# A graph block on one core: the projection weights' load moved behind the first normalization, and three low parts moved from GpSimd to VectorE

## The edit

The two loads of weights and bias move, on ScalarE's queue, from the start to behind the first chunk's normalization and the second chunk's root. ScalarE's copy of the transposed weights moves from behind the first chunk to behind the second. The low parts of tiles 22, 23 and 24 are computed on VectorE; GpSimd keeps tiles 12 to 21. A table store waits for the counts of both engines.

```diff
-POOL_CHUNK = 4
+POOL_LOW = range(12, 22)
...
             for c, (lo, hi) in enumerate(CHUNKS):
-                if c < POOL_CHUNK:
-                    sp.wait_ge(lo_done, hi)
-                else:
-                    sp.wait_ge(pool_lo_done, hi - CHUNKS[POOL_CHUNK][0])
+                by_pool_too = sum(i < hi for i in POOL_LOW)
+                sp.wait_ge(lo_done, hi - by_pool_too)
+                wait_past(sp, pool_lo_done, by_pool_too)
...
-            for i in range(CHUNKS[POOL_CHUNK][0], TILES):
+            for i in POOL_LOW:
                 pool.wait_ge(hi_done, i + 1)
...
-            act.dma_start(wqkv, w_qkv.rearrange("(a p) n -> p a n", p=P)).then_inc(weights_in, 16)
-            act.dma_start(bqkv[0:PARTS, :], b_qkv.rearrange("(a n) -> a n", a=1).broadcast_to([PARTS, 3 * C]))\
-              .then_inc(weights_in, 16)
             act.wait_ge(edges_padded, 1)
...
                 normalize(c)
                 if c == 0:
                     deviation(1)
-                if c == 0:
+                    act.dma_start(wqkv, w_qkv.rearrange("(a p) n -> p a n", p=P)).then_inc(weights_in, 16)
+                    act.dma_start(bqkv[0:PARTS, :], b_qkv.rearrange("(a n) -> a n", a=1).broadcast_to([PARTS, 3 * C]))\
+                      .then_inc(weights_in, 16)
+                if c == 1:
                     act.wait_ge(wkv_turned, 1)
...
             def low_parts(c):
-                for i in range(*CHUNKS[c]):
+                for i in [i for i in range(*CHUNKS[c]) if i not in POOL_LOW]:
                     dve.wait_ge(hi_done, i + 1)
...
-                if 0 < c <= POOL_CHUNK:
+                if 0 < c:
                     low_parts(c - 1)
...
                 if c == 6:
                     take_keys()
+            low_parts(len(CHUNKS) - 1)
```

## The computation

```python
xn = _layernorm(x, axis=-1)
x = x + gnn(xn, stack([src, dst]), edge_type_4) + mix(xn[None])[0]     # both read xn
x = x + ffn(_layernorm(x, axis=-1)[None])[0]
# gnn: for each of 4 relations, gather xn[src], sum it by dst over 50000 edges, divide by counts
# mix: qkv = (xn @ w_qkv + b_qkv), heads of 32; k and v are normalized, kv = k^T v, out = q @ kv
```

## The kernel as it stood

| what | value |
|---|---|
| time, median of 3 (lowest to highest) | 611.24 us (610.34 to 613.02) |
| profiled execution: its own time, span | 611.36 us, 609.5 us |
| busy: PE, DVE, ACT, POOL | 540.3, 467.4, 255.1, 413.4 us |
| chain that ended last, by engine | PE 73%, DVE 14%, the rest 3% or less each |
| 13 to 38 us: PE, DVE, ACT, POOL busy | 9.28, 20.25, 20.38, 14.27 of 25 us |
| 50 to 130 us: PE, DVE, ACT, POOL busy | 77.46, 66.83, 30.99, 60.81 of 80 us |
| ScalarE's last fp16 part (tile 24) | 39.23 to 39.65 us |
| GpSimd's wait for the table ahead of the first gather | 4.3 us |

### One profiled run, no edit

The page is one execution under the profiler, slowest core; times in us unless marked ns, Lnnn a source line. Parts: engine busy times, 40 slices in busy tenths (PEclk is TensorE's granted clock), DMA queues, the critical chain, the costliest instruction groups (busy, mean ns, idle before and its releaser), DMA issues.

```text
span 609.5 us, 14500 instructions
## 1 busy us (share of the span) xinstructions
PE 540.3 (89%) x4515; PEld 465.2 (76%) x4516; DVE 467.4 (77%) x1885; ACT 255.1 (42%) x694; POOL 413.4 (68%) x450
## 2 busy tenths in 40 slices
PE   4347999979999889999999889999997999999960
PEld 3324666658999768999999779999996999998850
DVE  4945988876567488878777888888889888778766
ACT  3863543325776524333343333333332334343321
POOL 8557777775777777777777777777777777750005
PEclk9658999986999989999999999999998999999995
DMA  9547678783555644444444444444444444440006
GB/s 240 157 128 195 176 201 265 209 266 96 155 156 167 181 145 131 130 131 130 132 131 131 131 129 137 143 126 136 138 131 131 131 131 130 131 122 18 2 1 210
DMA packets 58777, 87.30 MB, mean 143 GB/s; under 512 B 13310, under 2 KB 45581, under 8 KB 58702
## 3 DMA queue, kind: packets, MB, share of 16 engines
q0 software_dynamic: 18816, 51.41, 30.1%
q1 hardware_dynamic: 38864, 33.38, 18.5%
q10 hardware_dynamic: 1022, 1.59, 0.9%
HBM read 70.33 MB, written 16.00 MB: 142 GB/s over the span
## 4 chain that ended last, share of the span: by engine, by line
PE 73%; DVE 14%; issue 3%; DMA 3%; ACT 3%; DVEq 2%; SPq 1%; POOL 1%; POOLq 0%
PE bank L1573 14%; PE bank L1554 13%; PE bank L1586 13%; PE bank L1358 9%; PE bank L1422 4%; PE bank L1496 3%; PE bank L1506 3%; PE bank L1544 3%; PE bank L1362 2%; PE bank L1336 2%; PE bank L1430 2%; DMA acc<-in_x 2%; DVE node_w L1323 2%; DVE onehot L930 1%; DVE acc L990 1%
## 5 line engine op out<-in xcount | busy, mean ns | idle before, releaser
L529 POOL DMA_INDIRECT rows<-table,src_t x392 | 376.6, 961 | 127.8 <-issue 101.7
L1358 PEld LDWEIGHTS bank<-onehot,rows 128*128 128x128 f16 x1568 | 87.0, 99 | 41.6 <-issue 34.0
L1358 PE MATMUL bank<-onehot,rows 128*128 128x96 f16 x1568 | 98.2, 207 | 17.2 <-DVE onehot L930 5.8
L943 DVE TENSOR_TENSOR acc<-bank,acc 128x192 f32 x196 | 69.3, 354 | 46.4 <-PE bank L1362 42.5
L1554 PE MATMUL bank<-node_w,acc 128*125 128x256 f32 x400 | 97.1, 387 | 0.0
L1573 PE MATMUL bank<-ctmp,node_w 128*128 128x125 f32 x800 | 95.7, 278 | 0.3
L930 DVE TENSOR_SCALAR onehot<-keyrow,key_t 128x96 f16<-128x96 f16 x392 | 85.2, 273 | 10.8 <-issue 3.1
L1573 PEld LDWEIGHTS bank<-ctmp,node_w 128*128 128x128 f32 x800 | 91.4, 192 | 1.3 <-ACT ctmp L724 1.1
L1586 PE MATMUL bank<-node_w,work 128*125 128x256 f32 x400 | 90.9, 379 | 0.0
L1554 PEld LDWEIGHTS bank<-node_w,acc 128*125 128x125 f32 x400 | 74.1, 190 | 10.6
L1586 PEld LDWEIGHTS bank<-node_w,work 128*125 128x125 f32 x400 | 73.0, 188 | 9.8
(11 more groups left out here) (241 smaller groups left out, 780.2 us busy)
## 6 DMA issues: line engine op xcount, KB each, us to landing
rows<-table,src_t POOLq DMA_INDIRECT x392
xt_d<-acc SPq DMA_DIRECT2D x25, 125.0 KB
work<-xt_d SPq DMA_DIRECT2D x25, 125.0 KB
work<-xn_d SPq DMA_DIRECT2D x24, 128.0 KB
work<-base_d SPq DMA_DIRECT2D x24, 128.0 KB
xn_d<-acc SPq DMA_DIRECT2D x25, 112.0 KB
base_d<-work SPq DMA_DIRECT2D x25, 112.0 KB
out<-node_w SPq DMA_DIRECT2D x5, 560.0 KB
```

What stands on the lines that cost most here:

```text
L529: return pool.indirect_dma_start(into, None, table, bass.IndirectOffsetOnAxis(ap=idx, axis=0))
L943: dve.tensor_tensor(acc4[:, :, :, ds(col, NODES)], sums, acc4[:, :, :, ds(col, NODES)], ALU.add)
L1358: pe.matmul(bank[b][:, h * WIN:(h + 1) * WIN], rows_k[k][:, part * C + h * P:part * C + (h + 1) * P], hot_k[k], start=k == 0 and part == 0 ...
```

## Measured

Slower: a run takes 1.3% more time than it did.

The changed kernel takes 618.96 us (median of 6 runs, 618.14 to 619.65), the kernel before in the same runs 610.86 us (median of 6). The ratio is 1.0131, with a 95% interval of 1.0111 to 1.0150: slower by about 8.1 us. The profiled execution took 619.65 us, with a span of 617.9 us; TensorE's busy time is nearly what it was (541.0 us against 540.3 us), so the time went into waiting.

A forecast was written before the change was run, and what follows sets the result against it. The prediction took the chain of waits before the first gather as the bound: 2.2 us later from the weights' wait, less 1.1 given back, put the gathers about 1.1 us later, turning 611.24 into 612.3 us, range 609.2 to 615.0.

The forecast's parts named there:

- the landing near 15.5: Weights, issued on ScalarE near 9.1 instead of 0.80, land near 15.5 us; 6.4 us had passed from issue to first transpose.
- strongest way to slower: Weights land only with the whole of x, near 20; ScalarE idles until the transposes are through; 616.5 us; slower 0.12.
- The prediction's sum: Before the first gather: 2.2 us later through the wait, less 1.1 given back, so gathers start about 1.1 us later.
- The low parts gave back: GpSimd's last three low parts go to VectorE: 0.9 us less before the gathers, to 1.2 with stores less crowded.
- ScalarE would idle for the weights: Ahead of the third chunk's normalization ScalarE idles some 5 us, starting near 20.2 instead of 18.03.
- later VectorE steps wait for them too: VectorE steps behind also wait for the weights, so everything behind ScalarE's wait comes about 2.2 us later.
- The statistics of the third chunk did start sooner: Without 963 KB ahead of x, the statistics that waited until 13.19 should start some 3 us sooner.
- the forecast's own two ends: End of the last low parts: 40.83 on GpSimd before, 40.0 with the last three on VectorE.
- a shift of the first gather reaches the end nearly one to one: From 50 to 130 us TensorE is busy 77.46 of 80 us, so the first gather's shift nearly all reaches the end.

## Looking back

### Why the prediction was wrong

The forecast was 612.3 us, no change, with a range of 609.2 to 615.0; measured were 618.96 us against 610.86 us.

**The main cause of the measured outcome.** The weights and the bias, issued at 8.9 to 9.3 us instead of 0.8 to 1.3, landed at 20.8 us instead of 7.2, and what hangs on them stands in the fixed order of ScalarE and VectorE ahead of the normalization of the later chunks. With the two loads alone put back at the start, the kernel took 610.86 us against 618.96 us with them late, which is the whole loss.

**The step that failed: the landing near 15.5.** The prediction took the 6.4 us that had passed from issue to first use at the start of the kernel, and added it to the later issue at 9.1. From issue to first use 11.95 us passed there. At the start x was only being issued, and the weights' first packet moved 1.6 us behind the issue. At 9 us most of x had been issued, and the first packet moved 5.7 us behind the issue, at 14.55; from 12.75 to 14.5 us ScalarE's queue moved nothing and SyncE's 0.39 MB. Once it moved, the load took 5.5 us instead of 4.0. With 13 of x's 25 tiles issued behind the weights, the first packet moved 1.2 us behind the issue and the weights landed at 15.9. What was added was a duration measured with little issued ahead, to an issue with most of x ahead. Why x on the other queue keeps an issued load from starting is not shown. The Trainium skill, in "DMA: Bandwidth & Descriptors", section "Queues, rings and completion order", says that each transfer engine takes turns among the queues it has work for, a packet at a time. The trace agrees from 15 to 18 us (234 packets of ScalarE's queue against 236 of SyncE's); in other stretches it shows no such turns (183 against 570 from 9 to 12 us, and 241 against 72 from 3 to 5 us in the kernel before).

**The outcome was named, and priced too small.** The prediction's strongest way to slower was a landing near 20, with 616.5 us and a chance of 0.12 for slower. That is nearly what came: the weights landed at 20.8, and the last of x behind them, at 23.0 by its semaphore in the trace. The price was 2.5 us too low. The prediction's sum goes by ScalarE's start on the third chunk. That start moved from 18.03 to 25.32, which is 7.29 us, some 0.7 more than a landing at 20 gives by its sum. The copy of the bias on VectorE, which holds the sixth chunk's statistics, moved from 25.20 to 33.08, which is 7.88 us, and ScalarE's last fp16 part from 39.65 to 47.52, 7.87 us: 0.6 more. The low parts gave back 0.3 less than forecast, and 1.0 lies behind the first gather.

**The path: said in half.** The prediction said that ScalarE would idle for the weights, and that later VectorE steps wait for them too. The second half is what decides. With ScalarE's two copies moved one chunk later, its wait for the transposes fell from 10.06 to 4.28 us and the time stayed at 618.58 us, because VectorE's copy of the bias still came at 32.98 and held the statistics. With VectorE's bias steps one chunk later as well, and the landing as late as ever, the kernel took 613.64 us. Late data cost here through the order of instructions, and removing the wait on ScalarE moved it to VectorE. VectorE's steps alone were not moved.

**What held.** The statistics of the third chunk did start sooner without the weights ahead (9.82 instead of 13.19, 3.4 us where 3 were forecast), and that gain was spent in the wait. The low parts gave back about what was forecast: from ScalarE's last fp16 part to the first gather there passed 4.68 us instead of 5.47, 0.8 us against a forecast 0.9 to 1.2 (the forecast's own two ends, 40.83 and 40.0, give 0.83). That a shift of the first gather reaches the end nearly one to one held roughly: the gather moved by 7.08 us and the median by 8.1 us. The last microsecond is not settled; in the profiled execution of the changed kernel TensorE also waited on a gather of 6.20 us that was issued at 95.77.

**The copy's new place is not free either.** With the loads at the start and the rest of the change kept, TensorE idled 8.49 us ahead of the centering and then took 5.22 us for it instead of 2.94, and ScalarE waited for it. ScalarE's last fp16 part ended 1.2 us later than before and the low parts gave 0.75 us back, so the time did not change (610.86 us against 611.02 us). The prediction had no term for this.

### What to carry to other kernels

A load's time from issue to landing belongs to the stretch that it was measured in: before a load is moved later, read from the trace what its queue and the others have been given by then, and ask when its first packet will move, not only how long it moves. When data come later, follow every engine's fixed order to each step that depends on them and to what stands behind that step; a long wait (here ScalarE's 10.06 us) need not be the one that sets the end. A gain of 3 us ahead of such a chain is worth nothing if the chain then waits longer for what was moved.

### What the runs showed of the hardware that was not expected

Two queues on the same 16 transfer engines shared them very differently from stretch to stretch. From 15 to 18 us in the changed kernel they were equal by packets and not by bytes: ScalarE's queue moved 234 packets of 3 KB beside 236 of 1 KB on SyncE's, 0.70 MB against 0.23. In the kernel before, from 3 to 5 us, it was 241 packets against 72. And an issued load can stand still: in the changed kernel, from 12.75 to 14.5 us, ScalarE's queue moved no packet, though the weights had been issued at 8.87 and the last packet of the edges ahead of them had gone.

The 24 centering matmuls took 2.94 us in three kernels (the kernel before, the one with the last four chunks of x behind the weights, and the one with ScalarE's and VectorE's steps later) and 4.65 to 5.22 us in the other three, a median of 275 ns against 421 ns each. The clock separates them. In the changed kernel the length of a matmul falls within the group (count, then shortest, median and longest in ns, then the first and last start):

```profile
L1385 PE MATMUL bank<-acc x15: 421/421/582, 25.3 to 28.5; 128*128 128x128 f32 x15
...
L1385 PE MATMUL bank<-acc x8: 275/275/281, 28.9 to 29.7; 128*128 128x128 f32 x8
```

There the trace's first record of the granted clock begins, at 28.89, with 1.00, which is 2.4 GHz. Ahead of it nothing is recorded, and a table of stretches prints 1.00 there too. Where 0.50 is recorded, which is 1.2 GHz (29.85 to 31.5 us in the kernel before), matmuls of the same 128x128 size take 421 to 477 ns. So the 421 ns are those of the lower level. In all six traces the duration changes where the first record begins: at 10.28 us in the kernel before, 19.45 with x behind, 24.19 with all steps later, ahead of the centering each time, and at 23.18 with the loads put back, 28.89 in the changed kernel and 28.93 with ScalarE's copies later, inside it. TensorE had done the same twelve transposes and idled the same 1.67 us in the changed kernel and in the one with all steps later, and yet the clock rose 4.7 us apart; what sets the moment was not found. The Trainium skill, in "TensorE: Matmul & The Clock Gate", section "Part 1: The HAM clock gate (the "warmup" mystery)", warns that the clock's trace events have been seen to be unreliable on trn2; in these six traces they agree with the durations.
